# Adding the causal mask inside VectorE's maximum passes instead of in TensorE products

## The chip, the cores and the metric

One core of a Trainium2 chip runs one program. The metric is device microseconds of an execution, lower is better. A row of the profile comes from one execution recorded by the hardware profiler.

## The reference

Two transformer layers on an input of 4 batches, 512 tokens and 512 channels: causal attention with 32 heads of 16 channels, add and layernorm, a gated feed-forward block, add and layernorm; then a second attention with other rotary tables, add and layernorm, a projection with table-decoded weights, add and layernorm. What matters here is the attention of both layers:

```python
scores = jnp.einsum('bqhd,bkhd->bhqk', xq, xk) * scale
causal = jnp.tril(jnp.ones((T, T), dtype=bool))
scores = jnp.where(causal[None, None], scores, NEG_INF)
probs = jax.nn.softmax(scores.astype(jnp.float32), axis=-1).astype(xq.dtype)
out = jnp.einsum('bhqk,bkhd->bqhd', probs, xv).reshape(B, T, C)
return out @ wo.T
```

The second layer has the same with another scale and `-jnp.inf`.

## The kernel before

The program has four phases: attention 0, gated feed-forward, attention 1, decoded projection. The change touches only `attention_phase`, which is built twice (semaphores and tiles `a0_...`, `a1_...`).

**Steps.** Each attention runs a hand-written loop over steps `s`, 0 to 141, on every engine's queue; steps 0 to 127 each take one head of one batch (4 x 32 heads). Four heads are a quad `Q`. In step `s` TensorE issues, in this order:

- `scores(s, 0)`: query tile 3 against all 512 keys, into bank 4 (all of it);
- at `s % 4 == 1`, `max_rows`: one small product that transposes the maxima of the last quad;
- `values`, at three of four steps: part of the products of the exponentials with the values of an older quad;
- `scores_t(s - 7)`: the transposed scores of an older head, with its maxima as extra rows, into three other banks, from which ScalarE takes the exponentials;
- `scores(s, 1)`: query tiles 2 (384 keys) and 0 (128 keys), into bank 5; `scores(s, 2)`: query tile 1 (256 keys), into bank 6;
- a piece of projection work. In steps 22 to 117 there is one at all times: 48 steps with half a query or key group (6 matmuls of 512 columns), 24 with value projections (12 matmuls in an even step, none in the odd one behind it), 24 with half an output projection (6 matmuls). The other 32 steps of each attention (0 to 21 and 118 to 127) have little of this; call them the edges.

**The mask before.** Behind the score products of each part stands one more product on the same columns, `mask` (L1197): a bf16 identity times a bf16 tile `masks`, which adds -1e30 above the diagonal. Each head has three of them: 128 columns (part 0), 256 columns (part 1, for tiles 2 and 0 together, which lie side by side) and 128 columns (part 2). `scores_t` has three like them (L1242), with the transposed mask.

**The maxima before.** VectorE reads each part with `row_max` (L925, a TENSOR_REDUCE): part 0 as one maximum over 512, part 1 as four maxima over 128 (into `bm`), part 2 as one over 256. After a quad's last head it takes the maximum of three of the four numbers in `bm` (L1051) and copies the fourth (L1052). GpSimd's `max_planes` then splits the 16 maxima of the quad in three bf16 numbers, TensorE transposes them (L1222), ScalarE sends them by DMA into the rows of `qs` that `scores_t` multiplies (`m_a_mneg`).

**What holds the order.** There is one copy of the score banks, so `scores(s + 1, part)` waits until `row_max(s, part)` has been read (semaphore `s_read`, three counts per head); `row_max` waits for its part (`s_done`). VectorE's queue in a step is: the rotary multiply of a query or key group (L1013) or an addition of output rows (L946) or a tile split (L979), `row_max(s, 0)`, the lowest plane of a group (L898), at `s % 4 == 1` a transpose and a reciprocal (L932, L934) of the values' result, then `row_max(s, 1)` and `row_max(s, 2)`. A query or key group can only start on TensorE when the bank of the one before has been multiplied by VectorE (L1013) and copied in two halves by ScalarE (L757, L758).

Of the kernel before, what the change touches and what calls it, by code (L numbers as in the profile page):

```python
# [15 lines left out]
P = 128  # L16
# [22 lines left out]
EPS = 1e-5  # L39
BESIDE = 21  # L40
# [225 lines left out]
def attention_phase(nc, m, tag, x_in, xt_in, wts, cos_in, sin_in, ident_in, mask_in, x_out, xt_out,  # L266
# [5 lines left out]
    with ExitStack() as ctx:  # L272
# [21 lines left out]
        mneg = sb("mneg", 208896, [3 * QUAD * TT, 2, P], BF16)  # L294
        masks = sb("masks", 209408, [P, 2, 2 * P], BF16)
        identb = sb("identb", 210432, [P, P], BF16)
        fm = sb("fm", 210688, [P, 2, QUAD, TT])
        bm = sb("bm", 210816, [P, QUAD, 4])
# [49 lines left out]
        s_done, s_read, fmax_done = sem("s_done"), sem("s_read"), sem("fmax_done")  # L348
# [48 lines left out]
        def _(sp):  # L397
# [73 lines left out]
            sp.dma_start(at[:, :], mask_in).then_inc(const_in, 16)  # L471
# [90 lines left out]
        def _(pool):  # L562
# [38 lines left out]
            def max_planes(Q):  # L601
                f = fm[:, Q % 2, :, :].rearrange("p h i -> p (h i)")
                pool.wait_ge(fmax_done, 2 * Q + 2)
                pool.wait_ge(s_read, 3 * QUAD * (Q + 1))
                if Q >= 1:
                    pool.wait_ge(maxt_done, Q)
                pool.tensor_copy(mp[:, 0, :], f).then_inc(mp_step, 1)  # L607
                pool.wait_ge(mp_step, 3 * Q + 1)
                pool.tensor_tensor(f, f, mp[:, 0, :], ALU.subtract).then_inc(mp_step, 1)
                pool.wait_ge(mp_step, 3 * Q + 2)  # L610
                pool.tensor_copy(mp[:, 1, :], f).then_inc(mp_step, 1)
                pool.wait_ge(mp_step, 3 * Q + 3)
                pool.tensor_tensor(mp[:, 2, :], f, mp[:, 1, :], ALU.subtract).then_inc(mp_done, 1)
# [116 lines left out]
        def _(act):  # L730
# [78 lines left out]
            for n in range(GROUPS_QK + 1):  # L809
                if n < GROUPS_QK:  # L810
                    plane_high(n)
                if n < 2:
                    plane_middle(n)
                elif n > 2:
                    plane_middle(n - 1)
                if n == 2:
                    act.wait_ge(const_in, 32)
                    act.activation(identb[:, :], ident[:, :], ACT.Copy).then_inc(consts, 1)
                    act.activation(flat(masks), at[:, :], ACT.Copy).then_inc(consts, 1)
                if split_x and 4 <= n < 4 + KT:  # L820
                    weight_hi(2, n - 4)
# [54 lines left out]
        def _(dve):  # L876
# [46 lines left out]
            def row_max(G, part, out, c0, n, k):  # L923
                dve.wait_ge(s_done, 3 * G + part + 1)
                dve.tensor_reduce(out, ps[0][:, c0:c0 + n * k].rearrange("p (a k) -> p a k", k=k),  # L925
                                  AX.X, ALU.max).then_inc(s_read, 1)
# [77 lines left out]
            for s in range(S_END):  # L1004
# [18 lines left out]
                if s < NH:  # L1023
                    if h == 0 and Q >= 2:
                        dve.wait_ge(mp_done, Q - 1)
                    row_max(s, 0, fm[:, Q % 2, h, 3:4], 0, 1, T)
# [17 lines left out]
                if s < NH:  # L1044
                    if h == 0 and Q >= 1:
                        dve.wait_ge(fmax_done, 2 * Q)
                    row_max(s, 1, bm[:, h, :], NB, 4, P)
                    row_max(s, 2, fm[:, Q % 2, h, 1:2], 2 * NB, 1, 2 * P)
                    if h == 3:
                        dve.wait_ge(s_read, 3 * s + 3)  # L1050
                        dve.tensor_reduce(fm[:, Q % 2, :, 2], bm[:, :, 0:3], AX.X, ALU.max).then_inc(fmax_done, 1)  # L1051
                        dve.tensor_copy(fm[:, Q % 2, :, 0], bm[:, :, 3]).then_inc(fmax_done, 1)  # L1052
# [27 lines left out]
        def _(pe):  # L1080
# [106 lines left out]
            def scores(G, part):  # L1187
                q, c0 = G // QUAD, G % QUAD * T

                def one(i, start):  # L1190
                    return pe.matmul(ps[0][:, S_AT[i]:S_AT[i] + P * (i + 1)],  # L1191
                                     qs[0:ROWS, q % RING, c0 + i * P:c0 + (i + 1) * P],
                                     ks[0:ROWS, q % RING, c0:c0 + P * (i + 1)],
                                     start=start, stop=False, skip_group_check=True)

                def mask(a, n):
                    return pe.matmul(ps[0][:, a:a + n], identb[:, :], masks[:, 0, 0:n],  # L1197
                                     start=False, stop=True, skip_group_check=True)
# [5 lines left out]
                if part == 0:  # L1204
                    if G % QUAD == 0:
                        pe.wait_ge(stack_in[q % RING], 16 * len(Q_RUNS + K_RUNS) * (q // RING + 1))
                    one(3, True)
                    mask(384, P).then_inc(s_done, 1)
                elif part == 1:
                    one(2, True)  # L1210
                    one(0, False)
                    mask(768, 2 * P).then_inc(s_done, 1)
                else:
                    if G % QUAD == 1 and G >= 5:
                        pe.wait_ge(max_neg, G // QUAD)
                    one(1, True)
                    mask(1152, P).then_inc(s_done, 1)
# [7 lines left out]
            def scores_t(G):  # L1225
# [15 lines left out]
                def mask(a, n):  # L1241
                    return pe.matmul(ps[1][:, a:a + n], identb[:, :], masks[:, 1, 0:n],  # L1242
# [37 lines left out]
            pe.wait_ge(consts, 3)  # L1280
# [791 lines left out]
def causal_masks():  # L2072

    later = np.triu(np.ones((P, P)), 1) * -1e30
    return np.concatenate([later, later, later.T, later.T], axis=1).astype(np.float32)
# [66 lines left out]
```

## Time and profile before

| | |
|---|---|
| median of 3 runs | 1749.3 us (1741.62 to 1753.17) |
| the profiled execution | 1755.19 us, span 1753.4 us |
| busy: TensorE (PE) | 1557.8 us, 89% of the span |
| busy: VectorE (DVE) | 972.3 us, 55% |
| busy: ScalarE (ACT), GpSimd (POOL) | 727.5 us, 836.6 us |
| steps of attention 0 | from 40.9 us on, 128 steps |
| steps of attention 1 | from 1150.3 us on, 128 steps |

A matmul's duration in a row (0.22 us for 128 columns, 0.39 us for 512) covers its way through the engine; consecutive matmuls overlap, so what one costs is read from the distance between starts. The same holds in smaller measure for VectorE, where an instruction starts about 0.08 us before the recorded end of the one ahead of it.

### The profile page before, as it was taken

To read this page: it belongs to the slowest core of one execution; us is meant where nothing else is said; L and a number is where in the kernel's file an instruction comes from. 1 tells how busy PE (TensorE), PEld (TensorE's weight loads), DVE (VectorE), ACT (ScalarE), POOL (GpSimd) and SP (SyncE) were. 2 spreads that over 40 slices of the span, in tenths; PEclk is the share of its full clock that TensorE was granted. 3 is DMA by queue.
4 is the path that set the end of the run, shared out by engine and by line. 5 is a ranking of instruction groups with operands and counts; after the bars stand their busy time and mean duration, and the time that the engine had idled before them with its cause. 6 is when DMAs were issued, how large, how long until landed. Compare 5 with 4: busy or idle time off the path is not lost. (4 is left out here: it accounts for less than half of the span.)

```text
span 1753.4 us, 26241 instructions
## 1 busy us (share of the span) xinstructions
PE 1557.8 (89%) x9634; PEld 1055.1 (60%) x9634; DVE 972.3 (55%) x1752; ACT 727.5 (41%) x1298; POOL 836.6 (48%) x1070
## 2 busy tenths in 40 slices
PE   6779998899887789999999999867999999989786
PEld 4445555565554477878878878634565565555365
DVE  6566667567555667541321413466666766756547
ACT  3356646556644534321121212124654653644410
POOL 5236537537434747786284482331441531631233
PEclk9899999999998989999999999979999999999898
DMA  5455556565676483230130240345334445356531
GB/s 183 140 125 144 141 135 160 146 171 141 163 216 172 136 270 109 84 108 6 59 104 7 94 141 6 101 135 151 105 98 118 114 118 143 104 168 184 138 121 72
DMA packets 160400, 220.48 MB, mean 126 GB/s; under 512 B 16657, under 2 KB 122385, under 8 KB 156305
## 3 DMA queue, kind: packets, MB, share of 16 engines
q1 hardware_dynamic: 151312, 187.61, 37.9%
q0 software_dynamic: 5120, 29.36, 5.2%
q10 hardware_dynamic: 3840, 1.84, 0.4%
q8 instruction: 77, 1.26, 0.3%
q14 instruction: 51, 0.41, 0.1%
HBM read 151.91 MB, written 66.06 MB: 124 GB/s over the span
## 5 line engine op out<-in xcount | busy, mean ns | idle before, releaser
L925 DVE TENSOR_REDUCE m_a_fm<-banks 128x1 f32<-128x512 f32 (+1 forms) x512 | 278.8, 548 | 140.8 <-PE banks L1197 140.8
L1191 PE MATMUL banks<-m_a_ks,m_a_qs 96*128 96x512 bf16 (+3 forms) x1024 | 259.7, 310 | 40.0 <-DVE m_a_fm L925 23.6
L1236 PE MATMUL banks<-m_a_qs,m_a_ks 99*128 99x512 bf16 (+3 forms) x1024 | 235.1, 307 | 36.7 <-DMA m_a_qs<-m_a_mneg 31.3
L925 DVE TENSOR_REDUCE m_a_bm<-banks 128x4 f32<-128x512 f32 x256 | 175.4, 685 | 123.4 <-PE banks L1197 121.8
L784 ACT ACTIVATE m_a_pt<-banks 128x512 f32<-128x512 f32 x256 | 152.1, 594 | 181.5 <-PE banks L1242 179.9
L1236 PEld LDWEIGHTS banks<-m_a_qs,m_a_ks 99*128 99x128 bf16 x1024 | 91.1, 99 | 208.6 <-issue 99.7
L786 ACT ACTIVATE m_a_pt<-banks 128x768 f32<-128x768 f32 x256 | 207.4, 810 | 3.7 <-PE banks L1242 3.5
L1266 PE MATMUL banks<-m_a_pt,m_a_vaug 128*17 128x512 f32 (+3 forms) x2048 | 179.2, 445 | 4.7 <-ACT m_a_pt L786 2.7
L122 PE MATMUL banks<-m_x_hi,m_part 128*128 128x512 f32 x448 | 177.3, 396 | 5.8 <-DVE m_pl L1674 5.8
L124 PE MATMUL banks<-m_x_hi,m_part 128*128 128x512 f32 x448 | 175.7, 392 | 0.0
L123 PE MATMUL banks<-m_x_lo,m_part 128*128 128x512 f32 x448 | 175.6, 392 | 0.0
L1197 PE MATMUL banks<-m_a_masks,m_a_identb 128*128 128x128 bf16 (+1 forms) x768 | 175.2, 243 | 0.0
L1242 PE MATMUL banks<-m_a_masks,m_a_identb 128*128 128x128 bf16 (+1 forms) x768 | 173.4, 242 | 0.0
L1681 DVE TENSOR_TENSOR m_f_gate<-banks,m_f_gate 128x512 f32<-128x512 f32 x56 | 38.6, 689 | 239.0 <-ACT m_f_gate L1593 239.0
L1191 PEld LDWEIGHTS banks<-m_a_ks,m_a_qs 96*128 96x128 bf16 x1024 | 91.6, 100 | 103.3 <-issue 49.9
L678 POOL TENSOR_TENSOR m_a_wpiece<-m_a_wpiece 128x256 f32<-128x256 f32 x84 | 63.6, 757 | 185.6 <-DMA m_a_wpiece<-in_mean_w 185.6
L1530 POOL TENSOR_SCALAR m_f_code<-m_f_idx 128x256 f32<-128x256 int32 x120 | 141.7, 1181 | 8.7
L1593 ACT ACTIVATE m_f_gate<-banks 128x512 f32<-128x512 f32 x56 | 33.4, 596 | 252.5 <-PE banks L124 252.4
L607 POOL CAST m_a_mp<-m_a_fm 128x16 bf16<-128x16 f32 x64 | 13.8, 215 | 213.9 <-DVE m_a_fm L1052 212.6
L122 PE MATMUL banks<-m_part,m_f_h_hi 128*128 128x512 f32 x224 | 89.9, 401 | 12.5 <-DVE m_y L1691 11.8
L122 PEld LDWEIGHTS banks<-m_x_hi,m_part 128*128 128x128 f32 x448 | 85.0, 190 | 26.1 <-DVE m_pl L1674 6.6
L1532 POOL TENSOR_TENSOR m_f_nw<-m_f_nw,m_f_code 128x256 f32<-128x256 f32 x120 | 93.7, 781 | 10.0
(245 smaller groups left out, 3278.0 us busy)
## 6 DMA issues: line engine op xcount, KB each, us to landing
m_a_qs<-q_planes SPq DMA_DIRECT2D x64, 192.0 KB
m_a_ks<-k_planes SPq DMA_DIRECT2D x64, 192.0 KB
x<-m_y SPq DMA_DIRECT2D x44, 256.0 KB, 3.1
m_a_wpiece<-in_w SPq DMA_DIRECT2D x84, 128.0 KB, 3.6
m_a_wpiece<-in_mean_w SPq DMA_DIRECT2D x84, 128.0 KB, 6.9
m_raw<-in_w SPq DMA_DIRECT2D x21, 512.0 KB, 8.2
m_raw<-in_mean_w SPq DMA_DIRECT2D x21, 512.0 KB, 8.2
q_planes<-m_pl SPq DMA_DIRECT2D x24, 384.0 KB, 2.8
```

The source lines that it names most:

```text
L122: eng.matmul(out, lh, rh, start=start, stop=False)
L123: eng.matmul(out, lh, rl, start=False, stop=False)
L124: return eng.matmul(out, ll, rh, start=False, stop=stop)
L784: act.activation(pt[:, G % PTR, 0:T], ps[1][:, 0:T], ACT.Exp, scale=float(D) ** -0.5).then_inc(exp_done, 1)
L786: act.activation(pt[:, G % PTR, T:SC], ps[1][:, T:SC], ACT.Exp, scale=float(D) ** -0.5).then_inc(exp_done, 1)
L925: dve.tensor_reduce(out, ps[0][:, c0:c0 + n * k].rearrange("p (a k) -> p a k", k=k), AX.X, ALU.max).then_inc(s_read, 1)
L1191: return pe.matmul(ps[0][:, S_AT[i]:S_AT[i] + P * (i + 1)], qs[0:ROWS, q % RING, c0 + i * P:c0 + (i + 1) * P], ks[0:ROWS, q % RING, c0:c0 ...
L1197: return pe.matmul(ps[0][:, a:a + n], identb[:, :], masks[:, 0, 0:n], start=False, stop=True, skip_group_check=True)
L1236: return pe.matmul(ps[1][:, ST_AT[j]:ST_AT[j] + T - P * j], ks[0:rows, q % RING, c0 + j * P:c0 + (j + 1) * P], qs[0:rows, q % RING, c0 + P ...
L1242: return pe.matmul(ps[1][:, a:a + n], identb[:, :], masks[:, 1, 0:n], start=False, stop=True, skip_group_check=True)
L1266: last = pe.matmul(pv[32 * g:32 * g + D + 1, j * P:T], vaug[:, j, G % H, :], pt[:, G % PTR, ST_AT[j]:ST_AT[j] + T - P * j], start=j == 0, ...
L1530: st.inc(pool.tensor_scalar(code[:, n % 2, :], idx[:, :], float(n), value, ALU.is_equal, ALU.mult))
```

## The change

- TensorE's three `mask` products per head in `scores` go (L1197: 768 matmuls in the program, with their weight loads); the products of `scores_t` keep theirs.
- `row_max` becomes a `tensor_tensor_reduce`: it reads the scores, adds a bf16 row `later[:, T - c:T]` (zeros, then the diagonal's mask in the last 128 columns), writes the sum back where the scores stood, and puts the maximum in `fm`. It is now one pass per query tile: four per head, of 512, 384, 128 and 256 columns. Of part 1 only the second pass counts `s_read`.
- `bm`, the quad's extra maximum and copy (L1051, L1052) and their semaphore `fmax_done` go, since each pass writes its own number of `fm`.
- One more load from HBM and one more conversion at the start; `mneg` moves to another address. TensorE waits once for one more constant.

```diff
+LOWEST = -3.0e38
...
-        masks = sb("masks", 209408, [P, 2, 2 * P], BF16)
+        masks = sb("masks", 208896, [P, 2 * P], BF16)
+        later = sb("later", 209408, [P, T], BF16)
...
-            sp.dma_start(at[:, :], mask_in).then_inc(const_in, 16)
+            sp.dma_start(at[:, :], mask_in[:, 0:T]).then_inc(const_in, 16)
+            sp.dma_start(un[:, 0:8, :].rearrange("p a b -> p (a b)"), mask_in[:, T:T + 2 * P]).then_inc(const_in, 16)
...
-                pool.wait_ge(fmax_done, 2 * Q + 2)
                 pool.wait_ge(s_read, 3 * QUAD * (Q + 1))
...
-            def row_max(G, part, out, c0, n, k):
+            def row_max(G, part, i):
+                c = P * (i + 1)
+                region = ps[0][:, S_AT[i]:S_AT[i] + c]
                 dve.wait_ge(s_done, 3 * G + part + 1)
-                dve.tensor_reduce(out, ps[0][:, c0:c0 + n * k].rearrange("p (a k) -> p a k", k=k),
-                                  AX.X, ALU.max).then_inc(s_read, 1)
+                ins = dve.tensor_tensor_reduce(region, region, later[:, T - c:T], 1.0, LOWEST, ALU.add, ALU.max,
+                                               fm[:, G // QUAD % 2, G % QUAD, i:i + 1])
+                if i != 2:
+                    ins.then_inc(s_read, 1)
...
-                    row_max(s, 0, fm[:, Q % 2, h, 3:4], 0, 1, T)
+                    row_max(s, 0, 3)
...
-                    if h == 0 and Q >= 1:
-                        dve.wait_ge(fmax_done, 2 * Q)
-                    row_max(s, 1, bm[:, h, :], NB, 4, P)
-                    row_max(s, 2, fm[:, Q % 2, h, 1:2], 2 * NB, 1, 2 * P)
-                    if h == 3:
-                        dve.wait_ge(s_read, 3 * s + 3)
-                        dve.tensor_reduce(fm[:, Q % 2, :, 2], bm[:, :, 0:3], AX.X, ALU.max).then_inc(fmax_done, 1)
-                        dve.tensor_copy(fm[:, Q % 2, :, 0], bm[:, :, 3]).then_inc(fmax_done, 1)
+                    row_max(s, 1, 2)
+                    row_max(s, 1, 0)
+                    row_max(s, 2, 1)
...
                 if part == 0:
...
-                    one(3, True)
-                    mask(384, P).then_inc(s_done, 1)
+                    one(3).then_inc(s_done, 1)
                 elif part == 1:
-                    one(2, True)
-                    one(0, False)
-                    mask(768, 2 * P).then_inc(s_done, 1)
+                    one(2, stop=False)
+                    one(0, start=False).then_inc(s_done, 1)
                 else:
...
-                    one(1, True)
-                    mask(1152, P).then_inc(s_done, 1)
+                    one(1).then_inc(s_done, 1)
```

VectorE's queue in attention 1 around step 41, from the transpose of a quad's values to the part-1 maxima of the next head, before (`m_a_fm` and `m_a_bm` are `fm` and `bm`, `banks` the score banks; "x2" joins part 2 of step 41 and part 0 of step 42):

```order
L932 STREAM_TRANSPOSE m_a_u<-banks 128x512
L934 RECIPROCAL m_a_rec<-m_a_u 128x16
L925 TENSOR_REDUCE m_a_bm<-banks 128x4
L925 TENSOR_REDUCE m_a_fm<-banks 128x1 x2
L925 TENSOR_REDUCE m_a_bm<-banks 128x4
```

The same place in the changed kernel, up to the same point:

```order
L938 STREAM_TRANSPOSE m_a_u<-banks 128x512
L940 RECIPROCAL m_a_rec<-m_a_u 128x16
L929 ISA banks,m_a_fm<-banks,m_a_later 128x384
L929 ISA m_a_fm 128x1
L929 ISA banks,m_a_fm<-banks,m_a_later 128x128
L929 ISA m_a_fm 128x1
L929 ISA banks,m_a_fm<-banks,m_a_later 128x256
L929 ISA m_a_fm 128x1
L929 ISA banks,m_a_fm<-banks,m_a_later 128x512
L929 ISA m_a_fm 128x1
L929 ISA banks,m_a_fm<-banks,m_a_later 128x384
L929 ISA m_a_fm 128x1
```

Each pass is two instructions: the pass itself, which writes the banks, and a 128x1 instruction that writes the maximum into `fm` and carries the count. Three instructions per head become eight.

TensorE's queue at the end of step 41 and the start of step 42 in attention 1, before:

```order
L1191 MATMUL banks<-m_a_ks,m_a_qs 128x384
L1191 MATMUL banks<-m_a_ks,m_a_qs 128x128
L1197 MATMUL banks<-m_a_masks,m_a_identb 128x256
L1191 MATMUL banks<-m_a_ks,m_a_qs 128x256
L1197 MATMUL banks<-m_a_masks,m_a_identb 128x128
L1191 MATMUL banks<-m_a_ks,m_a_qs 128x512
L1197 MATMUL banks<-m_a_masks,m_a_identb 128x128
L1236 MATMUL banks<-m_a_qs,m_a_ks 128x512
```

The same place in the changed kernel:

```order
L1194 MATMUL banks<-m_a_ks,m_a_qs 128x384
L1194 MATMUL banks<-m_a_ks,m_a_qs 128x128
L1194 MATMUL banks<-m_a_ks,m_a_qs 128x256
L1194 MATMUL banks<-m_a_ks,m_a_qs 128x512
L1232 MATMUL banks<-m_a_qs,m_a_ks 128x512
```

The three mask products are gone and nothing else on TensorE has changed place.

## Rows read from the trace of the kernel before

**Rows 1.** Windows by stage: middle of attention 0, first edge and middle of attention 1
```profile
core 0: us, PE busy (x) PEld busy (x) DVE busy (x) ACT busy (x) POOL busy (x), PEclk, DMA share, GB/s
...
126.00:542.00 416.00, 377.43 (x2744) 227.81 (x2746) 256.68 (x493) 242.54 (x501) 222.27 (x302) 0.98 0.61 159
...
1150.00:1231.00 81.00, 63.07 (x427) 37.10 (x428) 51.55 (x107) 30.75 (x51) 13.57 (x33) 0.84 0.51 147
1231.00:1615.00 384.00, 367.49 (x2724) 223.87 (x2722) 249.95 (x489) 203.79 (x343) 148.35 (x223) 0.99 0.45 127
```

**Rows 2.** Groups by line and form: count, busy us, mean ns, idle before
```profile
L925 DVE TENSOR_REDUCE m_a_bm<-banks 128x4 f32<-128x512 f32 x256 | 175.4, 685 | 123.4 <-PE banks L1197 121.8
L925 DVE TENSOR_REDUCE m_a_fm<-banks 128x1 f32<-128x512 f32 x256 | 175.2, 684 | 140.8 <-PE banks L1197 140.8
L1197 PE MATMUL banks<-m_a_masks,m_a_identb 128*128 128x128 bf16 x512 | 115.1, 225 | 0.0
L925 DVE TENSOR_REDUCE m_a_fm<-banks 128x1 f32<-128x256 f32 x256 | 105.6, 412 | 0.0
L1197 PE MATMUL banks<-m_a_masks,m_a_identb 128*128 128x256 bf16 x256 | 71.9, 281 | 0.0
L862 ACT ACTIVATION_READ_ACCUMULATOR m_a_wpiece<-m_a_wpiece 128x1 f32 x84 | 16.3, 194 | 0.0
```

**Rows 3.** Timeline of PE in step 42: start us, duration us
```profile
1308.57 0.22 PE L1197 MATMUL banks<-m_a_masks,m_a_identb 128*128 128x128 bf16 x1
1308.63 0.38 PE L1236 MATMUL banks<-m_a_qs,m_a_ks 99*128 99x512 bf16 x1
...
1309.43 0.38 PE L1191 MATMUL banks<-m_a_ks,m_a_qs 96*128 96x384 bf16 x2
1309.65 0.27 PE L1197 MATMUL banks<-m_a_masks,m_a_identb 128*128 128x256 bf16 x1
1309.76 0.27 PE L1191 MATMUL banks<-m_a_ks,m_a_qs 96*128 96x256 bf16 x1
```

**Rows 4.** Timeline of DVE, steps 41 and 42
```profile
1307.95 0.25 DVE L934 RECIPROCAL m_a_rec<-m_a_u 128x16 f32<-128x16 f32 x1
1308.38 0.69 DVE L925 TENSOR_REDUCE m_a_bm<-banks 128x4 f32<-128x512 f32 x1 [0.18 <-PE banks L1197]
1308.99 1.01 DVE L925 TENSOR_REDUCE m_a_fm<-banks 128x1 f32<-128x256 f32 x2
1309.96 0.69 DVE L925 TENSOR_REDUCE m_a_bm<-banks 128x4 f32<-128x512 f32 x1
```

**Rows 5.** Timeline of DVE, the two small instructions behind a quad
```profile
1316.47 0.17 DVE L1051 TENSOR_REDUCE m_a_fm<-m_a_bm 128x4 f32<-128x12 f32 x1
1316.56 0.16 DVE L1052 COPY m_a_fm<-m_a_bm 128x4 f32<-128x4 f32 x1
1316.62 0.68 DVE L925 TENSOR_REDUCE m_a_fm<-banks 128x1 f32<-128x512 f32 x1
```

**Rows 6.** Timeline of all engines between two query or key groups
```profile
1277.27 0.69 DVE L1013 TENSOR_TENSOR m_a_work<-banks,m_a_cosr 128x512 f32<-128x512 f32 x1 [0.59 <-PE banks L124]
...
1278.62 0.59 ACT L758 ACTIVATE m_a_work<-banks 64x512 f32<-64x512 f32 x1
...
1279.26 0.50 PE L122 MATMUL banks<-m_x_hi,m_wq_hi 128*128 128x512 f32 x1 [0.45 <-ACT m_a_work L758]
```

**Rows 7.** Waits of PE in the middle of attention 0: us, times, longest us
```profile
PE banks L122 <- ACT m_a_work L758: 15.4, 20, 1.9
PE banks L122 <- DVE m_pl L979: 12.2, 7, 5.7
```

**Rows 8.** Waits of PE in the middle of attention 1
```profile
PE banks L122 <- ACT m_a_work L758: 7.5, 12, 1.5
```

**Rows 9.** Waits of PE in the first edge of attention 1
```profile
PE banks L1236 <- DMA m_a_qs<-m_a_mneg: 8.5, 2, 5.7
PE banks L1222 <- DVE m_a_fm L925: 1.6, 2, 0.8
```

More of the change, by code:

```diff
@@ L293, in attention_phase @@
         wpiece = sb("wpiece", 204800, [P, SLOTS, 2, PIECE])
-        mneg = sb("mneg", 208896, [3 * QUAD * TT, 2, P], BF16)
-        masks = sb("masks", 209408, [P, 2, 2 * P], BF16)
+        mneg = sb("mneg", 146432, [3 * QUAD * TT, 2, P], BF16)
+        masks = sb("masks", 208896, [P, 2 * P], BF16)
+        later = sb("later", 209408, [P, T], BF16)
         identb = sb("identb", 210432, [P, P], BF16)
         fm = sb("fm", 210688, [P, 2, QUAD, TT])
-        bm = sb("bm", 210816, [P, QUAD, 4])
         mp = sb("mp", 210880, [P, 3, QUAD * TT], BF16)
@@ L347, in attention_phase @@
         v_copied = sem("v_copied")
-        s_done, s_read, fmax_done = sem("s_done"), sem("s_read"), sem("fmax_done")
+        s_done, s_read = sem("s_done"), sem("s_read")
         mp_step, mp_done, maxt_done, max_neg = sem("mp_step"), sem("mp_done"), sem("maxt_done"), sem("max_neg")
@@ L816, in _ @@
                 if n == 2:
-                    act.wait_ge(const_in, 32)
+                    act.wait_ge(const_in, 48)
                     act.activation(identb[:, :], ident[:, :], ACT.Copy).then_inc(consts, 1)
-                    act.activation(flat(masks), at[:, :], ACT.Copy).then_inc(consts, 1)
+                    act.activation(later[:, :], at[:, :], ACT.Copy).then_inc(consts, 1)
+                    act.activation(masks[:, :], un[:, 0:8, :].rearrange("p a b -> p (a b)"), ACT.Copy).then_inc(consts, 1)
                 if split_x and 4 <= n < 4 + KT:
@@ L1023, in _ @@
                 if s < NH:
+                    if s == 0:
+                        dve.wait_ge(consts, 4)
                     if h == 0 and Q >= 2:
                         dve.wait_ge(mp_done, Q - 1)
-                    row_max(s, 0, fm[:, Q % 2, h, 3:4], 0, 1, T)
+                    row_max(s, 0, 3)
                 n = qk_at(s - 4)
@@ L1188, in scores, with one @@
                 q, c0 = G // QUAD, G % QUAD * T
-                def one(i, start):
+                def one(i, start=True, stop=True):
                     return pe.matmul(ps[0][:, S_AT[i]:S_AT[i] + P * (i + 1)],
@@ L1193, in one @@
                                      ks[0:ROWS, q % RING, c0:c0 + P * (i + 1)],
[L1194 to L1198, printed above, removed]
+                                     start=start, stop=stop, skip_group_check=True)
                 if G >= 1:
@@ L1241, in mask @@
                 def mask(a, n):
-                    return pe.matmul(ps[1][:, a:a + n], identb[:, :], masks[:, 1, 0:n],
+                    return pe.matmul(ps[1][:, a:a + n], identb[:, :], masks[:, 0:n],
                                      start=False, stop=True, skip_group_check=True)
@@ L1279, in _ @@
                     queries_keys(n, (k,))
-            pe.wait_ge(consts, 3)
+            pe.wait_ge(consts, 4)
             for s in range(S_END):
@@ L2074, in causal_masks @@
     later = np.triu(np.ones((P, P)), 1) * -1e30
-    return np.concatenate([later, later, later.T, later.T], axis=1).astype(np.float32)
+    return np.concatenate([np.zeros((P, T - P)), later, later.T, later.T], axis=1).astype(np.float32)
 def two_layers(nc, x, xt, l0, ffn, l1, rope0, rope1, ident, masks, w_idx, absmax, bias, out):
```

## The prediction

> **What bounds the kernel now.** I read the windows by stage first, then the groups by line, then the waits of TensorE, and last the timelines of single steps. The change is in the two attentions, and each of them has a middle (steps 22 to 117, always some projection work on TensorE) and edges. In the windows the middle of attention 1 takes 384 us for its 96 steps, 4.0 us each, and TensorE is busy for 367 of them at a granted clock of 0.99; the middle of attention 0 takes 416 us, 4.3 each, busy for 377 at 0.98 [rows 1]. So in the middles TensorE's own stream sets the pace, and what is cut out of it is gained unless something else is waited for. VectorE is busy for 250 and 257 us there, 2.6 and 2.7 us per step [rows 1]: off the path, with 1.4 us per step to spare in attention 1. In the first edge of attention 1 TensorE is busy for 63 of 81 us at a clock of 0.84 [rows 1], and what it waits for is the chain of the maxima: their DMA (8.5 us in two waits) and the last pass of the head before, ahead of the product L1222 [rows 9].
>
> **What leaves TensorE.** A mask of 128 columns takes 0.06 us from its start to the next matmul's (1308.57 to 1308.63), one of 256 columns 0.11 us (1309.65 to 1309.76) [rows 3]. Per head: 0.06 + 0.11 + 0.06 = 0.23 us. The recorded means of 225 and 281 ns [rows 2] are lengths through the engine, not costs, so the 187 us of busy time that go are no measure. All 256 heads at 0.23 give 59 us, the most that this side can bring at full clock.
>
> **What VectorE gets.** Before, a 512-column pass holds the engine for 0.61 us (1308.38 to 1308.99) [rows 4], and in the row of two passes behind it the 512-column one must start 0.68 us before that row's end, so the 256-column one holds it for 1.01 - 0.68 = 0.33 us [rows 4, 2]. That is 0.06 us fixed and 1.1 ns per column. Before, per head: 0.61 + 0.61 + 0.33, plus a quarter of the 0.15 us from L1051's start to the next pass [rows 5] and of the wait for the engine to run dry ahead of it: 1.6 us. After: 0.61 + 0.47 + 0.20 + 0.33 = 1.6 us for the four passes, if a column of the new pass costs what one of the old does, and four of the 128x1 instructions that deliver the maxima. The trace of before has neither. For the pass: the old pass below, twice its rate above, since it writes each column back into the bank it reads from; I take the lower one, as the rows have VectorE reading banks at this rate and nothing that halves it. A gain has no reason: the columns are the same 1280. For the small instruction, call what it adds to the queue r: 0.07 us below, the distance between starts of two small instructions behind each other (1316.56 to 1316.62) [rows 5]; 0.25 us above, the whole length of the reciprocal [rows 4]. I take 0.1, because L1051 and L1052 (168 ns long, 0.08 apart) [rows 5] are of this size, and ScalarE's instruction of the same purpose is 194 ns long [rows 2]. VectorE then gets 0.4 us per head more: 3.0 us per step in the middle, against a step that falls to 3.8. It doesn't become the bound by its sum.
>
> The Trainium skill (page "VectorE: DVE Perf Modes", section on the errata) charges each VectorE instruction a fixed 58 cycles, 120 with a bank as source, at 0.96 GHz, and column counts on top. By it a head would go from about 1.71 us to 2.08, an estimate: the same 0.4 us more. The rows show about half of that fixed part for a pass (0.06 us), since starts overlap.
>
> **Where the 0.23 us is not gained.** (1) Query and key groups: from the end of one to the start of the next TensorE waits for VectorE's multiply (1277.27) and ScalarE's two copies (the second from 1278.62), and the wait has its own length: 0.45 us of idle at 1279.26 [rows 6]. A step with such a wait only gets a longer one. There are 20 in attention 0 and 12 in attention 1 [rows 7, 8]: 32 x 0.23 = 7.4 us lost. VectorE was idle for 0.59 us ahead of that multiply [rows 6]; its three last instructions of the head before add 3 x 0.1, so the multiply still starts on time. (2) Tile splits that wait for stores (L979, 7 in attention 0 [rows 7]; I allow 3 more in attention 1): 10 x 0.23 = 2.3 us. (3) Odd value steps with the values' transpose, two per batch in three batches of both attentions, 12 in all. Here VectorE is late already: the reciprocal ends at 1308.20, part 1 runs from 1308.38 [rows 4], and TensorE asks for its bank at 1309.43 [rows 3]. After, the two passes of part 1 end at about 1308.3 + 0.47 + 0.1 + 0.20 + 0.1 + 0.08 = 1309.27, and TensorE asks 0.23 + 0.06 earlier, at 1309.14: 0.13 us of a new wait, and 0.2 more for part 2 behind it. Each such step loses its 0.23 and 0.1 on top: 4 us. All other waits on a longer pass are covered by the 1.4 us of projection matmuls (six of 512 columns at the same 0.23 us) between part 2 of one head and part 0 of the next; without that cover, 3r per head would show.
>
> (4) The edges, 2 x 32 steps or 16 quads: no such cover. The chain of a quad goes through the last passes of its heads, and TensorE's wait ahead of L1222 (0.8 us each [rows 9]) grows by about 3r = 0.3 us, while the masks that go from the chain are few. The removed quad reduction returns 0.15. I set the masks' gain at nothing there and the loss at 16 x 0.3 = 5 us.
>
> **The sum.** 192 middle steps x 0.23 = 44 us, less 7.4, 2.3 and 4, less 5 at the edges: 25 us. Against the profiled execution's 1755.2 us that is 1730; its time lies 5.9 us above the median of the runs shown, and against that median it is 1724. I hand in the middle, 1727.
>
> **The rivals.**
> *Nothing overlaps.* The small instruction starts only when its pass has run out, and the next pass only behind it: 0.69 + 0.55 + 0.28 + 0.41 (lengths, [rows 2] and worked out between) + 4 x 0.19 = 2.7 us per head, 1.1 more than before; VectorE has 3.7 us in a step of 3.8. Then the multiply L1013 is 0.25 us late at each of the 48 group starts (up to -12 us), the 12 value steps lose 0.7 each (-8), and the 16 edge quads 1.2 each (-19): 44 - 7 - 2 - 12 - 8 - 19 = -4, so 1753 against the median and 1759 against the profiled execution. It decides from r of about 0.2. For it: the maximum is only there when the last column is through. Against it: the small rows of before start 0.08 us apart. The section "The DRAIN you can't avoid" of the same page says it this way, that the next instruction doesn't start until the pipeline is empty; the rows show a start 0.08 us ahead of the recorded end.
> *Slower: writing the bank back halves the pass.* 1280 columns x 1.1 ns more, 1.4 us, and 0.4: VectorE has 4.4 us per step, more than the 4.0 and 4.3 that a step takes now. 192 x 0.25 and 64 x 0.8 us: about 100 us more, 1850. It turns to slower from about 1 us more per head. Against it: nothing in the rows has a pass that reads and writes one bank, so nothing excludes it.
> *The gain goes into ScalarE's chain.* ScalarE is busy for 243 of 416 us in attention 0 [rows 1], and a faster TensorE turns more of the 48 group starts and the exponentials into waits on it: 24 steps more lose their 0.23 and the tile stores take the rest: 10 us gained, 1742.
>
> **How the numbers follow.** A measurement can tell about 1% from no change, 17 us. The forecast has 0.56, and its own range, from r of 0.07 with edges that gain (45 us) to r of 0.14, is 1705 to 1732: faster by over 1%. No overlap has 0.26, of which 0.18 within 1% and 0.08 above it (r of 0.25, a fixed cost of the new pass on top). ScalarE's chain has 0.10, within 1%. The halved pass has 0.08. That makes faster 0.56, same 0.28, slower 0.16. The range takes the first three cases, from 1705 to 1766.
>
> **What would show it.** Right: starts of neighbouring score matmuls without the 0.06 and 0.11 us between them; the pass of 512 columns near 0.69 us, the small instruction below 0.2 us and about 0.1 from its start to the next; middles of about 366 and 399 us; TensorE's waits on L758 longer than 0.45; new waits of TensorE on VectorE in the odd value steps. Wrong: a 512-column pass over 1 us, VectorE over 3.6 us busy per step, middles as long as now, or edges longer by more than 10 us in all.

## The result, and the profile after

| | before | after |
|---|---|---|
| median | 1746.8 us (11 runs, 1741.6 to 1753.4) | 1730.5 us (11 runs, 1725.4 to 1736.8) |
| ratio | | 0.9903 [0.9886, 0.9921] |
| span of the profiled execution | 1753.4 us | 1730.6 us |
| middle of attention 0, attention 1 | 416.8, 387.3 us | 408.2, 372.2 us |

The change saves 0.97%, 16 to 17 us. The profiled execution of before took 1755.2 us, longer than any of the 11 runs in the table, so the two spans differ by more, 22.8 us. A middle is here, and in all that follows, the distance between the starts of the 512-column score products of steps 22 and 118. It differs between profiles: in attention 0 the kernel before has 416.8, and run e2 below, which takes the same time, 412.8; in attention 1, the changed kernel and four runs below with the same instructions there have 369.6 to 375.0. So one pair of profiles tells a middle's gain only to about 5 us.

Windows by stage, to set beside [rows 1], the middles cut at the starts of steps 22 and 118. The kernel before, attention 0 and 1:

```profile
122.80:539.60 416.80, 378.35 (x2746) 228.66 (x2744) 257.20 (x494) 243.28 (x502) 221.82 (x302) 0.98 0.61 159
1230.60:1617.90 387.30, 370.79 (x2747) 226.07 (x2744) 252.79 (x494) 205.50 (x345) 149.37 (x224) 0.99 0.45 127
```

The changed kernel, with the first edge of attention 1 between:

```profile
core 0: us, PE busy (x) PEld busy (x) DVE busy (x) ACT busy (x) POOL busy (x), PEclk, DMA share, GB/s
125.80:534.00 408.20, 358.44 (x2458) 209.29 (x2457) 272.72 (x929) 242.00 (x502) 220.96 (x301) 0.97 0.61 162
1148.00:1224.00 76.00, 54.74 (x357) 29.88 (x358) 54.62 (x202) 29.77 (x51) 12.91 (x32) 0.85 0.53 156
1224.10:1596.30 372.20, 348.50 (x2459) 206.07 (x2456) 271.45 (x930) 205.09 (x345) 149.04 (x224) 0.99 0.47 132
```

TensorE's busy time fell by 22.3 us in attention 1's middle (96 x 0.23 is 22.1) and by 19.9 in attention 0's. The lengths fell by 15.1 and 8.6: TensorE's idle time rose from 17 to 24 us in attention 1, and from 38 us (416.8 - 378.35) to 50 (408.2 - 358.44) in attention 0.

The passes of VectorE by form, beside [rows 2] (count, busy us, mean ns, idle before):

```profile
L929 DVE CUSTOM_DVE_ANT_0 banks<-banks,m_a_later 128x512 f32<-128x512 f32 x256 | 178.9, 699 | 105.9 <-PE banks L1194 105.9
L929 DVE CUSTOM_DVE_ANT_0 banks<-banks,m_a_later 128x384 f32<-128x384 f32 x256 | 145.3, 568 | 97.2 <-PE banks L1194 94.2
L929 DVE DVE_READ_ACCUMULATOR2_ANT m_a_fm<- 128x1 f32 x1024 | 143.5, 140 | 0.0
L929 DVE CUSTOM_DVE_ANT_0 banks<-banks,m_a_later 128x256 f32<-128x256 f32 x256 | 118.7, 463 | 0.0
L929 DVE CUSTOM_DVE_ANT_0 banks<-banks,m_a_later 128x128 f32<-128x128 f32 x256 | 84.5, 330 | 0.0
```

And one head's passes in its queue (timeline of VectorE, the place of [rows 4]):

```profile
1297.95 0.25 DVE L940 RECIPROCAL m_a_rec<-m_a_u 128x16 f32<-128x16 f32 x1
1298.27 0.57 DVE L929 CUSTOM_DVE_ANT_0 banks<-banks,m_a_later 128x384 f32<-128x384 f32 x1
1298.75 0.14 DVE L929 DVE_READ_ACCUMULATOR2_ANT m_a_fm<- 128x1 f32 x1
1298.75 0.33 DVE L929 CUSTOM_DVE_ANT_0 banks<-banks,m_a_later 128x128 f32<-128x128 f32 x1
...
1299.00 0.46 DVE L929 CUSTOM_DVE_ANT_0 banks<-banks,m_a_later 128x256 f32<-128x256 f32 x1
...
1299.38 0.73 DVE L929 CUSTOM_DVE_ANT_0 banks<-banks,m_a_later 128x512 f32<-128x512 f32 x1
...
1300.03 0.60 DVE L929 CUSTOM_DVE_ANT_0 banks<-banks,m_a_later 128x384 f32<-128x384 f32 x1
```

The small instruction and the next pass start at the same moment (1298.75), so it adds nothing to the queue. A pass holds the engine for 0.48, 0.25, 0.38 and 0.65 us: 1.0 ns per column ((0.38 - 0.25) / 128) and about 0.12 fixed. A head takes 1.76 us against 1.6 before.

On TensorE the four score products of a step now follow each other. From the first one's start (1297.85) to the first product behind the four are 0.54 us:

```profile
1297.85 0.71 PE L1194 MATMUL banks<-m_a_ks,m_a_qs 96*128 96x384 bf16 x4
1298.39 0.38 PE L1232 MATMUL banks<-m_a_qs,m_a_ks 99*128 99x512 bf16 x1
1298.62 0.22 PE L1238 MATMUL banks<-m_a_masks,m_a_identb 128*128 128x128 bf16 x1
1298.96 0.39 PE L1232 MATMUL banks<-m_a_qs,m_a_ks 99*128 99x128 bf16 x2
...
1299.47 0.49 PE L1194 MATMUL banks<-m_a_ks,m_a_qs 96*128 96x384 bf16 x3
```

Before, the same stretch ran from 1307.85 to 1308.63 [rows 3], 0.78 us; here is its start:

```profile
1307.85 0.38 PE L1191 MATMUL banks<-m_a_ks,m_a_qs 96*128 96x384 bf16 x2
```

Between two query or key groups (timeline of all engines; the pattern of [rows 6]):

```profile
1268.52 0.69 DVE L1019 TENSOR_TENSOR m_a_work<-banks,m_a_cosr 128x512 f32<-128x512 f32 x1 [0.25 <-PE banks L125]
...
1269.25 0.59 ACT L758 ACTIVATE m_a_work<-banks 64x512 f32<-64x512 f32 x1 [0.41 <-DVE m_a_work L1019]
...
1269.87 0.59 ACT L759 ACTIVATE m_a_work<-banks 64x512 f32<-64x512 f32 x1
...
1270.51 0.50 PE L123 MATMUL banks<-m_x_hi,m_wq_hi 128*128 128x512 f32 x1 [0.68 <-ACT m_a_work L759]
```

The chain multiply, copy, copy is as long as it was (1268.52 to 1270.51, 1.99 us; before 1277.27 to 1279.26, [rows 6]), and TensorE, with less to do meanwhile, waits 0.68 us in place of 0.45: the 0.23 us are all in the wait.

TensorE's waits (total us, times, longest), first in the middle of attention 0, beside [rows 7], then in that of attention 1, beside [rows 8], then in the whole first edge of attention 1:

```profile
PE banks L123 <- ACT m_a_work L759: 19.5, 20, 1.8
PE banks L123 <- DVE m_pl L985: 13.1, 7, 5.3
...
PE banks L123 <- ACT m_a_work L759: 10.5, 14, 1.5
PE banks L123 <- DVE m_pl L985: 7.1, 6, 5.1
...
PE banks L1194 <- DVE m_a_fm L929: 1.2, 2, 0.6
...
PE banks L1194 <- DVE m_a_fm L929: 8.7, 9, 4.8
...
PE banks L1218 <- DVE m_a_fm L929: 3.0, 3, 1.1
```

The whole first edge before (1150 to 1231; [rows 9] are of a part of it):

```profile
PE banks L1191 <- DVE m_a_fm L925: 5.8, 4, 4.4
PE banks L1222 <- DVE m_a_fm L925: 2.5, 3, 0.8
```

### The profile page after: what moved, and what is told of

Its sections match the earlier page's. It is cut to its first block and busy times, and to the rows that moved or that the text cites. A ratio compares the mean times of both kernels' runs of the same rounds, so it can differ in the third digit from the quotient of the medians.

```text
span 1730.6 us, 25799 instructions
## 1 busy us (share of the span) xinstructions
PE 1505.0 (87%) x8866; PEld 1000.6 (58%) x8866; DVE 1018.2 (59%) x2904; ACT 726.3 (42%) x1300; POOL 834.9 (48%) x1070
## 5 line engine op out<-in xcount | busy, mean ns | idle before, releaser
L929 DVE CUSTOM_DVE_ANT_0 banks<-banks,m_a_later 128x512 f32<-128x512 f32 (+3 forms) x1024 | 478.3, 515 | 203.1 <-PE banks L1194 200.1
L1232 PE MATMUL banks<-m_a_qs,m_a_ks 99*128 99x512 bf16 (+3 forms) x1024 | 239.2, 310 | 41.9 <-DMA m_a_qs<-m_a_mneg 34.8
L1194 PE MATMUL banks<-m_a_ks,m_a_qs 96*128 96x512 bf16 (+3 forms) x1024 | 231.2, 312 | 49.3 <-DVE m_a_fm L929 35.0
L1238 PE MATMUL banks<-m_a_masks,m_a_identb 128*128 128x128 bf16 (+1 forms) x768 | 175.2, 244 | 0.0
L679 POOL TENSOR_TENSOR m_a_wpiece<-m_a_wpiece 128x256 f32<-128x256 f32 x84 | 62.2, 741 | 182.9 <-DMA m_a_wpiece<-in_mean_w 182.8
L929 DVE DVE_READ_ACCUMULATOR2_ANT m_a_fm<- 128x1 f32 x1024 | 143.5, 140 | 0.0
L123 PEld LDWEIGHTS banks<-m_x_hi,m_part 128*128 128x128 f32 x448 | 85.3, 190 | 26.9 <-DVE m_pl L1670 6.2
L123 PE MATMUL banks<-m_part,m_f_h_hi 128*128 128x512 f32 x224 | 89.3, 399 | 11.3 <-DVE m_y L1687 10.6
L125 PEld LDWEIGHTS banks<-m_x_hi,m_part 128*128 128x128 f32 x448 | 85.0, 190 | 18.2
```

The source lines that it names most:

```text
L123: eng.matmul(out, lh, rh, start=start, stop=False)
L125: return eng.matmul(out, ll, rh, start=False, stop=stop)
L929: ins = dve.tensor_tensor_reduce(region, region, later[:, T - c:T], 1.0, LOWEST, ALU.add, ALU.max, fm[:, G // QUAD % 2, G % QUAD, i:i + 1])
L1194: return pe.matmul(ps[0][:, S_AT[i]:S_AT[i] + P * (i + 1)], qs[0:ROWS, q % RING, c0 + i * P:c0 + (i + 1) * P], ks[0:ROWS, q % RING, c0:c0 ...
L1232: return pe.matmul(ps[1][:, ST_AT[j]:ST_AT[j] + T - P * j], ks[0:rows, q % RING, c0 + j * P:c0 + (j + 1) * P], qs[0:rows, q % RING, c0 + P ...
L1238: return pe.matmul(ps[1][:, a:a + n], identb[:, :], masks[:, 0:n], start=False, stop=True, skip_group_check=True)
```

## The experiments

All times stand against the kernel before, run in turn with them; a gain in us is (1 - ratio) x 1747. Two theories stood first. A: the gain comes from TensorE's side alone, VectorE's longer queue costs nothing, and what is missing of 59 us was swallowed by waits whose length TensorE doesn't set. B: TensorE's side brings more, and VectorE's queue takes part of it back.

**TensorE's side alone.** The kernel before without its score masks:

```diff
-                    mask(384, P).then_inc(s_done, 1)
+                    one(3).then_inc(s_done, 1)
```

> The kernel before with its three mask products per head on TensorE left out and VectorE's three old maximum passes kept: TensorE's side of the change alone. The maxima then also see keys behind the query, and so that no exponential underflows their scale is a quarter, so the output is another one; the instructions of all engines but TensorE are those of before. Theory A (the missing part of the 59 us is lost on TensorE's side, at group starts and tile waits of fixed length and at the edges; VectorE's longer queue costs little): 1722 to 1732, near the changed kernel's 1730. Rival B (VectorE's longer queue eats it): 1700 to 1712.

Measured: 1731.7 us, ratio 0.9894 [0.9869, 0.9918]. The old maximum passes with no mask at all are as fast as the whole change. The middles gain 17.1 us in attention 1 and 4.3 in attention 0 against the profile of before, 15.6 and 0.3 against that of e2.

**VectorE's side alone.** The changed kernel with mask products (of zeros) put back on TensorE:

```diff
-                    one(3).then_inc(s_done, 1)
+                    one(3, stop=False)
+                    mask(384, P).then_inc(s_done, 1)
```

> The changed kernel with three products per head put back on TensorE at the old places and in the old sizes; they add columns of zeros, so the result is the same. VectorE's side of the change alone. Theory A: 1746 to 1754, nearly the kernel before. Rival B: 1765 to 1785.

Measured: 1749.7 us, ratio 0.9998 [0.9976, 1.0019]. Four masked passes with their small instructions cost nothing that can be measured, to within 4 us. A holds, B falls.

**Half of it.** Part 1 stays as before, parts 0 and 2 are masked on VectorE.

```diff
-                    row_max(s, 1, 2)
-                    row_max(s, 1, 0)
+                    dve.tensor_reduce(bm[:, h, :], ps[0][:, NB:2 * NB]..., AX.X, ALU.max)
```

> The changed kernel with part 1 as before: its mask product on TensorE (as two of 128 columns, at 0.12 us per head) and the one old pass with four maxima, the extra maximum and copy behind a quad; parts 0 and 2 by the new passes. Half of the masks' columns are gone. Theory A: half of the gain of 16 us, 1737 to 1741. Rival B (VectorE's queue, now 0.1 us per head shorter than in the changed kernel, counts as much as TensorE's columns): 1727 to 1733.

Measured: 1737.7 us, 0.9929 [0.9902, 0.9955]: between the two kernels, though the interval just holds the whole change's 0.9903.

**The wait at group starts, shortened in both kernels.** ScalarE's second copy is left out (behind the first batch), and the first counts for both:

```diff
-                act.activation(rope_b(n)[0:64, :], pj[64:P, :], ACT.Copy).then_inc(swapped, 1)
-                act.activation(rope_b(n)[64:P, :], pj[0:64, :], ACT.Copy).then_inc(swapped, 1)
+                act.activation(rope_b(n)[0:64, :], pj[64:P, :], ACT.Copy).then_inc(swapped, 2)
```

> The changed kernel with the second of ScalarE's two copies at each query or key group start after the first batch left out (half of the rotated rows then hold old numbers). The chain from one group's end to the next group's start gets about 0.6 us shorter. Theory A (that chain, of fixed length, takes the gain at group starts): the 34 waits of 0.45 us and more go, and with them the lost 0.23 us: 1706 to 1716. Rival (group starts are not what holds): 1726 to 1732.

> The kernel before, without the second of ScalarE's two copies at each group start (output differs). With the masks still on TensorE, VectorE's queue has its old length. Theory A (the group starts swallow the saved masks because their wait has a fixed length): a shorter wait helps the kernel before as it helped the changed one, 4 to 9 us, so 1738 to 1744, and the gap to the changed kernel with one copy (1723.8) stays near the 17 us of the change, or grows to 20 where steps with a group start now gain too. Rival B (the copies' wait is hidden by something else before the change, so that only the changed kernel profits): 1745 to 1749, gap 21 to 25 us.

Measured: 1723.8 us (0.9843 [0.9819, 0.9868]) with the change, 1734.7 us (0.9917 [0.9894, 0.9939]) without. Neither expectation met it. By the ratios the shorter wait brought the kernel before 14 us and the changed one 10, so the change is worth 13 us here (0.0074 x 1747; 11 by the medians). The two intervals leave about 6 us of doubt: it is not shown to be less than with both copies, but it is not 7 us more either. The wait at group starts does take 0.23 us of the steps that hold it, but taking it away doesn't hand them back: other waits are still there, or new. In the changed kernel with one copy, middle of attention 1:

```profile
PE banks L123 <- DVE m_pl L984: 7.3, 6, 5.3
...
PE banks L1217 <- DVE m_a_fm L928: 2.7, 2, 1.3
PE banks L123 <- ACT m_a_work L758: 1.9, 2, 0.9
```

**The second copy given to VectorE.** A version meant to beat the change:

```diff
+                    dve.tensor_copy(rope_b(n)[64:P, :], pj[0:64, :]).then_inc(swapped, 1)
```

> A candidate: the changed kernel with the second of the two half copies of a group taken by VectorE, right behind its multiply, instead of by ScalarE, so that both copies run beside each other; the output is the reference's. For it: TensorE's wait on the second copy (19.5 us in 20 waits, 10.5 in 14 with the change) is shortened by up to one copy's 0.59 us each. Against it: VectorE's queue gets about 0.5 us more right ahead of the passes of a head, at each of the 96 groups, and in the run with one copy TensorE already began to wait for VectorE's maxima. Expected 1722 to 1731, likeliest 1727; slower than 1733 would show that VectorE's queue has no room left at group starts.

Measured: 1743.7 us, 0.996 [0.9943, 0.9978], slower than the change by 10 us by the ratios, 13 by the medians. Middle of attention 1:

```profile
PE banks L1220 <- DVE m_a_fm L928: 12.0, 9, 2.7
```

L1220 is the product that transposes the maxima. The query and key steps with `s % 4 == 1`, which hold it, grew by 1.3 us on average (0 to 4.3). So VectorE has spare time in the sum (2.83 us of 3.9 per step), but not ahead of a quad's last maximum, which goes on through GpSimd to TensorE.

**What holds attention 0.** Beside its heads attention 0 loads 84 pieces of the next phase's weights, two halves of 128 KB each into one of two slots. GpSimd subtracts the mean half (L679), ScalarE sums the absolute values one step later (L864), and SyncE asks for a piece (L456) only when ScalarE has summed the one two before it. Waits of GpSimd, ScalarE and SyncE's queue in the middle of attention 0, changed kernel:

```profile
POOL m_a_wpiece L679 <- DMA m_a_wpiece<-in_mean_w: 144.9, 39, 13.5
...
ACT m_a_wpiece L864 <- POOL m_a_wpiece L679: 34.5, 16, 5.9
...
SPq L456 <- ACT m_a_wpiece L864: 167.4, 43, 9.1
```

It is a ring: the load waits for ScalarE, GpSimd for the load, ScalarE for GpSimd. It was there before, too:

```profile
POOL m_a_wpiece L678 <- DMA m_a_wpiece<-in_mean_w: 148.7, 38, 12.2
...
ACT m_a_wpiece L862 <- POOL m_a_wpiece L678: 31.5, 15, 4.8
...
SPq L455 <- ACT m_a_wpiece L862: 178.1, 45, 9.4
```

Both kernels without the pieces:

```diff
-        PIECES = [(5 + 4 * i // 3, i) for i in range(B * BESIDE)] if pairs else []
+        PIECES = []
...
+            if pairs:
+                dve.memset(sums[:, :, :], 5.8).then_inc(abs_done, B * BESIDE)
```

> The kernel before, without the 84 weight pieces that attention 0 loads and works on beside its heads (their loads, GpSimd's subtraction and ScalarE's sum of absolute values; a constant stands in for the sums, so the output differs). This is the base for the run below; only the difference between the two counts. Estimate for itself: attention 0's middle falls from about 415 us towards the 387 of attention 1, but keeps its 8 more group starts, so 395 to 405 us, and the program takes 1722 to 1742. Under the theory that the pieces' work on ScalarE (84 passes over 128 columns blocks) and GpSimd makes attention 0's group starts late, TensorE's wait on the second copy there falls from 15.4 us in 20 waits to below 12.

> The changed kernel, without the same 84 weight pieces of attention 0 (output differs). Theory A (attention 0 gains only about 5 us in its middle because the pieces keep ScalarE and GpSimd late there): without them its middle gains what attention 1's gains, 13 to 16 us, and the program is 24 to 30 us faster than the kernel before without pieces. Rival B (the loss in attention 0 lies in the tile splits, the DMA of the maxima or the group starts, whose length the pieces do not set): the difference stays at 15 to 20 us and the middle of attention 0 gains 4 to 9 us.

Measured: 1700.7 us (0.9718 [0.9691, 0.9744]) and 1676.8 us (0.9583 [0.956, 0.9607]). The change is worth 24 us here, just below the range of A and above that of B, and 7 us more than with the pieces, with about 6 us of doubt. The kernel before, taken alone, gained more than expected (1722 to 1742). Windows of the middle of attention 0, the kernel before without pieces, then the changed one without:

```profile
114.00:492.00 378.00, 367.44 (x2745) 224.28 (x2742) 252.51 (x494) 213.88 (x358) 168.92 (x230) 1.00 0.47 126
```

```profile
118.00:480.00 362.00, 345.09 (x2459) 204.35 (x2457) 271.77 (x930) 213.76 (x358) 168.69 (x230) 1.00 0.49 131
```

By the starts of steps 22 and 118 this middle gains 16.6 us (378.5 to 361.9), against 8.6 with the pieces. Attention 1, which never has pieces, gains 8.7 in this pair (383.7 to 375.0) and 15.1 in the first, so a part of such differences is from one profile to the next. TensorE's busy time falls by 22.4 us in these two windows, at a granted clock of 1.00 in both, against 19.9 with the pieces, at 0.98 and 0.97; its idle time rises by 6.4 us in place of 11.3. So more of what the pieces take is waiting than clock. TensorE's waits in this middle without them, the kernel before, then the changed one, against 15.4 in 20 and 12.2 in 7 [rows 7], and 19.5 in 20 and 13.1 in 7:

```profile
PE banks L122 <- ACT m_a_work L758: 7.5, 12, 1.5
PE banks L122 <- DVE m_pl L981: 2.2, 4, 0.9
...
PE banks L123 <- ACT m_a_work L759: 10.6, 14, 1.5
PE banks L123 <- DVE m_pl L987: 4.0, 7, 1.7
```

So the pieces reach TensorE mostly through copies of ScalarE and tile splits that come late. In the kernel before, too, this middle is 38 us shorter without them.

Is it their traffic, or the waiting and the work? The pieces loaded, and nothing done with them:

```diff
-                    sp.wait_ge(abs_done, i - SLOTS + 1)
+                    sp.wait_ge(piece_in[i % SLOTS], 32 * (i // SLOTS))
```

> The changed kernel with the 84 weight pieces of attention 0 still loaded (2 x 128 KB each) but neither GpSimd's subtraction nor ScalarE's sum done on them, so no engine waits for a piece (a constant stands in for the sums, the output differs). It lies between the changed kernel (1730.5, middle of attention 0 408 us) and the one without any pieces (1676.8, middle 362 us). Theory A (the pieces cost time since GpSimd waits for their loads at the head of its queue, 145 us in 39 waits, and ScalarE for GpSimd, 34.5 us in 16 waits, so that both come late to the work of the groups): most of the 54 us is gone, 1678 to 1692, middle of attention 0 362 to 375. Rival B (the loads' traffic slows the other transfers of attention 0): 1705 to 1730, middle over 390.

Measured: 1687.7 us, 0.9662 [0.9629, 0.9696], middle of attention 0 370.1 us. Of the 54 us that the pieces cost, 43 are gone with all their traffic still there.

This run takes away both the waits and the work of GpSimd and ScalarE. The next two leave the work and move only the loads. The mean half is asked for first, and waits only for GpSimd's subtraction two pieces before, its last reader:

```diff
-                if i >= SLOTS:
-                    sp.wait_ge(abs_done, i - SLOTS + 1)
-                for s in range(2):
+                for s in (1, 0):
+                    if i >= SLOTS:
+                        sp.wait_ge((abs_done, diff_done)[s], i - SLOTS + 1)
```

> A candidate: the changed kernel with the two loads of a weight piece in the other order, the mean half first, and that one waiting only for GpSimd's subtraction of the piece two before (which is its half's last reader) and not for ScalarE's sum. The output is the reference's. If the late load is what holds GpSimd (144.9 us in 39 waits, the last of a piece's two loads lands 6.5 us after its issue, the first 3.1), the last one now lands up to 3 us earlier: GpSimd's waits fall below 100 us, the middle of attention 0 falls from 408 to 390 to 403 us, the program to 1712 to 1726. Rival: the wait for ScalarE's sum ahead of the other half still sets the moment: 1727 to 1735.

Measured: 1719.2 us, 0.9846 [0.9812, 0.9879]: 11 us faster than the change, and the fastest version with all its work. The middle of attention 0 is 400.7 us. Its waits:

```profile
POOL m_a_wpiece L679 <- DMA m_a_wpiece<-in_w: 127.2, 38, 13.7
...
ACT m_a_wpiece L864 <- POOL m_a_wpiece L679: 23.2, 10, 6.2
```

GpSimd waits 18 us less, though not below the 100 expected, and ScalarE 11 us less. In the other candidate the second half is asked for one step later:

```diff
+                if piece_of.get(s + 1) is not None and piece_of[s + 1] >= SLOTS:
+                    load_piece(piece_of[s + 1], 0)
```

> The same candidate with the other half asked for one step later on SyncE's queue, so that the wait for ScalarE's sum (167.4 us in 43 waits on that queue) holds up less of what stands behind it. For it: stores and loads of the planes are issued earlier, SyncE's wait falls below 120 us. Against it: the half itself may be issued later, and GpSimd waits for it as long as now. Expected 1705 to 1728, likeliest 1718; over 1732 would show that the later request costs more than the freed queue brings.

Measured: 1740.0 us, 0.9971 [0.9944, 0.9998], middle of attention 0 421.8 us. GpSimd waits as long as with the change, and SyncE's queue isn't freed: its waits for pieces, 167.4 us with the change, come to 155.1 and 15.8.

```profile
POOL m_a_wpiece L683 <- DMA m_a_wpiece<-in_w: 144.0, 41, 10.6
...
SPq L456 <- POOL m_a_wpiece L683: 155.1, 29, 9.9
...
SPq L456 <- ACT m_a_wpiece L868: 15.8, 20, 3.4
```

With work and bytes the same, the order of requests on SyncE's queue moves this middle from 400.7 to 421.8 us: a later request is enough to make attention 0 longer.

The kernel before with the mean half first:

> The kernel before with the two loads of a weight piece in the other order and the mean half waiting for GpSimd's subtraction only (the edit of the candidate that took 1719.2 us with the change). Theory A (the late pieces hold back the change's gain in attention 0 more than they hold back the kernel before, since the shorter steps of TensorE leave them less time): the edit brings less here than the 11 us that it brought with the change, 2 to 7 us, so 1740 to 1745, and the change is worth 20 to 26 us with it, near the 24 us that it is worth without any pieces. Rival B (the edit saves the same in both kernels): 10 to 13 us, 1733 to 1737, and the change is worth 16 to 18 us as before.

Measured: 1737.0 us, 0.996 [0.9936, 0.9985]. The edit brings 7 us by the ratio and 9 by the medians, on the border of both expectations, so the change is worth 18 to 20 us with it, with about 7 of doubt. Whether the shorter steps of TensorE make the ring worse stays open.

## Why the prediction came out as it did

The forecast, 1727 us and faster by over 1%, was 3.5 us from the median of 1730.5, which lies inside its own range; the saving, 0.97%, fell just short of the 1%. But the gain was counted as 25 us and came out as 16 to 17. That the forecast stands so near is in part luck: its base, between 1749.3 and 1755.2, was above the 1746.8 of the longer series, and its terms missed both ways. Step by step:

- **The masks' price, 0.23 us per head: right.** The stretch of four score products fell from 0.78 to 0.54 us, and the kinds of steps of attention 1 with no wait gained 0.25 to 0.29 us on average.
- **VectorE's extra 0.4 us per head: too much.** r was 0.1 in the sum and measured 0 to 0.01 (the small instruction starts with the next pass). The fixed part of a pass was too small, 0.12 us and not 0.06, its columns right. In sum 0.15 to 0.2 us per head, and 2.83 us busy per step (271.45 / 96), not 3.0. Run e2 shows that it costs nothing, to within 4 us.
- **Loss at group starts: the wait as said, its meaning not.** 0.68 for 0.45 us, at 20 and 14 starts; in the two middles these waits grew by 4.1 and 3.0 us, 7.1 in all. Of attention 1's query and key steps those with `s % 4 == 2`, which hold such a start, gained nothing. But with the wait shortened the change was worth 13 us and not 24, so the 7.4 us are not a term that can be taken out alone.
- **Tile splits: as said, in one pair of profiles.** In attention 0 their waits went from 12.2 us in 7 [rows 7] to 13.1 in 7, in attention 1 to 7.1 in 6, 2.6 us more in all against 2.3; no run changed them alone. Attention 1 before:

```profile
PE banks L122 <- DVE m_pl L979: 5.4, 3, 5.0
```

- **The stall of odd value steps, 4 us: wrong.** Those steps of attention 1 gained 0.18 to 0.23 us. (The parts of the sum for it add up to 1309.25, not 1309.27.) At the place worked out, part 1's passes start at 1298.27, 0.07 us behind the reciprocal's end; before, they had waited 0.18 us for TensorE's mask [rows 4], and the sum kept some of that. TensorE came for the bank only at 1299.47, after an idle stretch at 1298.62, and found it read.
- **Edges, 5 us lost: not settled.** Over the four edges, by the starts of their steps, they took 3 us less in all than in the profile of before (234.1 against 237.3), and 7 more than in that of e2 (227.2). TensorE's waits for VectorE's maxima did grow in the first edge of attention 1, 8.7 and 3.0 us against 5.8 and 2.5, but that edge as a whole fell from 80.3 to 75.9 us. One edge differs by up to 4 us between the profiles of the kernel before and of e2, which take the same time.
- **The granted clock: put at nothing.** The 59 us were counted "at full clock". Over all executions the mean granted clock was 0.954 to 0.957 in the kernel before and 0.956 in e2, but 0.949 with the change and 0.947 in e1: without the masks TensorE is more often at the lower of its two levels, 1.2 in place of 2.4 GHz. (1 - clock) x span is 76 to 80 us before and 89 with the change. So the clock can have taken at most 9 to 13 us of the gain, an estimate, since TensorE isn't always busy. The clock fell without the pieces as well (0.964 to 0.958). No run held it, so its share stays open.
- **"In the middles TensorE's own stream sets the pace": this failed in attention 0.** Predicted were middles of 366 and 399 us, 18 and 17 less (35 together, while the sum's own terms leave 30). Attention 1 gave 15 less, attention 0 between 0 and 9, by the profiles of before, e2, this change and e1. The prediction read that TensorE was busy for 377 of 416 us there [rows 1], and named 15.4 and 12.2 of the other 39 as waits [rows 7] that would take 0.23 us each; it did not ask why ScalarE and the stores are late there. The runs without pieces show a good part of the answer: this middle then gains 16.6 us, and the change 24.

The rivals. *Nothing overlaps* fell with r. *The halved pass* fell with the 699 ns of the 512-column pass against 684 [rows 2]. *The gain goes into ScalarE's chain* was priced at 1742 and 10 in 100, and had the direction right for attention 0: there part of the gain goes into a chain through ScalarE. But no 24 more starts began to wait, they stayed at 20 with longer waits (19.5 us in place of 15.4); behind them stands the ring of weight pieces, which no rival named.

The Trainium skill (page "VectorE: DVE Perf Modes", section on the errata) charges a VectorE instruction from a bank to SBUF a fixed 120 cycles at 0.96 GHz, 0.125 us by estimate. The 0.12 us of the new passes, which write the bank instead, are of that size; the 0.06 us from start to start of the old ones, which go to SBUF, are not.

## What to carry to other kernels

What is cut from the busiest engine is worth its distance between starts only where nothing else sets the pace; before counting it, look at the idle tenth of that engine, and at the waits of the other engines' queues, for a ring (load, use, free, load) that keeps its own time, and compare the granted clock before and after. When a gain is missing, run each half of the change alone: here that cleared VectorE in two runs. A wait at a fixed-length chain is not a term to be added back: take it away, and other waits remain.

## What was not expected of the hardware

A VectorE pass that adds a row, writes each column back into the bank that it reads, and keeps a running maximum takes 1.0 ns per column and 0.12 us fixed, no slower per column than a plain maximum (1.1 ns). The instruction that delivers its maximum is 140 ns long, and takes no time in the queue: 1298.75 for both it and the next pass. The same page of the Trainium skill, in its section "Two Vector instructions with no wait between them", counts an operation that writes out its accumulator as two instructions, and the rows agree; both start before the recorded end of the pass ahead (1298.27 + 0.57 = 1298.84).
